# A fused attention and mixture-of-experts layer: attention's result is no longer turned and is divided on GpSimd, its rows of maxima are turned by VectorE and laid by DMA

## The chip, the cores and the metric

One core of a Trainium2 chip runs the whole layer. The metric is the device time of one execution in microseconds, as the median of several runs.

## The reference

One layer on 2048 tokens of width 256, in float32: an adaptive layer norm, latent attention with 16 heads, a residual, a second layer norm and a mixture of 32 experts. What matters here is the attention:

```python
q = rmsnorm(x @ q_a_w.T, q_a_ln) @ q_b_w.T          # 16 heads of 64 + 64 (rope)
ckv = x @ kv_a_w.T                                  # a latent c of 32 and one rope key of 64
kv = rmsnorm(c, kv_a_ln) @ kv_b_w.T                 # keys (64) and values (128) of each head
query, key = concat(q_nope, rope(q_pe)), concat(k_nope, rope(k_pe))
attn = softmax(query @ key.T / sqrt(128))           # over all 2048 keys
out = (attn @ v) reshaped to 2048 x 2048, @ o_w.T
x = x + ga * out
h = layernorm(x) * (1 + cb) + sb
x = x + gb * (routed experts, 6 of 32 for each token, and a shared expert of h)
```

## The kernel before, in words

The kernel is four blocks behind each other, with a barrier of all engines between: `mods_and_weights` (projections, keys, absorbed weights), `attention`, `mixture` (token loop, shared expert, routed experts) and `combine`.

**Attention** works in the latent space: keys and values of all heads are the 32 latent columns c, so a head's result is attn @ c, 32 numbers for a query, and `wov` (values' and output's weights in one) is applied in the mixture. The loop runs over 16 heads and two halves of the queries. A half head, number m = 2h + half, has 1024 queries, in two chunks c of 512 columns that sit on partitions 0 to 63 and 64 to 127, and 16 key tiles `kt` of 128. All five engines walk through it in an order written out by hand by `plan(g, ...)`, in eight groups g of two key tiles:

- **TensorE.** `score`: the products of a key tile with the queries, in five parts (high and low halves in f16) into one of two banks pairs `p_s`. The fifth part multiplies `kc_one` with `qc_lo`, whose row C = 32 (and row 96 for the second chunk) holds the negated maximum of each query, so the scores come out with the maximum taken off. In group g the scores of key tiles 2g + 2 and 2g + 3 are made, in group 7 those of tiles 0 and 1 of the next half head. `weigh`, at the end of each group: the weights of tiles 2g and 2g + 1 times the latent columns into `p_o`; the latent has a column of ones at C, so row C of p_o is the sum of the weights. `maximum`: ahead of time, for the next half head, rough scores (two parts) of 128 queries by 512 keys into one bank of a ring of three, 32 of them in groups 0 to 5. Also through the ring: `project_rope` at the end of group 5, `project_rest` at the end of group 6 (queries of the half head after the next), `turn` at the start of group 1 and `rows` late in group 6. Two matmuls on 64 partitions each, of the two chunks, run side by side; such a pair is the unit below.
- **ScalarE** takes the exponent of each p_s twice, as f32 (`prob`) and as f16 (`prob_hi`).
- **GpSimd** subtracts, `prob_lo` = prob - prob_hi, 16 times in a half head (L813).
- **VectorE** reduces each ring bank to 128 maxima (L885), and behind the last of them reduces those to `maxneg` (L888). It turns queries by the rope (`project_rope`, L856 to L864), splits them into f16 halves (`split`: qr_hi L870, qc_hi L872, qr_lo L874, qc_lo L876), and at the start of the next half head copies p_o out (`copy_out`, L901).

The ring's order is fixed: each user has a number (`use_of`), and bank number use mod 3; TensorE may start use n when use n - 3 has been given back (`ring_used`). The order within a half head is `EVENTS`: the maxima, with turn, rope, rows and rest between, 36 in all.

`turn` (before): att_t, the copied p_o (64 rows of each chunk, of which 33 count), is transposed by four matmuls with `ident` into a ring bank (L1004); VectorE takes the reciprocal of column C (L908) and writes the quotient, by tokens, into `cbar` (L910). `rows` (before): maxneg, 128 queries by 4 x 33 columns, is multiplied with `identr` into a ring bank (L996), and VectorE writes its two rows, divided by 1024, into qc_lo (L895, L896). SyncE's queue holds 129 loads of zeros into the table of expert rows (`expert_rows`), issued at the start of attention in one go, and the routing's constants.

**The mixture's token loop** goes over 16 tiles of 128 tokens: `turn_att` transposes a tile's 512 columns of cbar (L1617), ScalarE copies them to `ctb` (L1301), `project` multiplies with wov (L1626), VectorE adds x and takes the norm (L1393 to L1403), `turn_h` and `logits` follow; between them VectorE chooses experts for three groups of tiles and writes slots, and GpSimd scatters 96 times (L1280). The routed experts start when the last scatter has landed.

Of the kernel before, what the change touches and what calls it, by code (L numbers as in the profile page):

```python
# [15 lines left out]
ds = bass.ds  # L16
# [6 lines left out]
H = 16  # L23
# [23 lines left out]
STEPS_V = 2 * 9  # L47
# [10 lines left out]
BATCH = 2  # L58

# [30 lines left out]
def program(nc, a, out):  # L90

    top = ExitStack()
    with top:
# [14 lines left out]

        ranked_dram = nc.dram_tensor("ranked_out", [SLOT_TILES * P + TOPK * S, D], F32, kind="Internal").ap()

        att = ExitStack()
        with att:
# [8 lines left out]
            attention(nc, hT, weff, c_hi, c_lo, cosq, sinq, keys, ident, a, routing, slots_dram, cbar)  # L121
        ffn(nc, a, x, ident, mod, wov, cbar, routing, slots_dram, ranked_dram, out)


def mods_and_weights(nc, a, x, ident, ones, mod, wov, hT, weff, c_hi, c_lo, cosq, sinq, keys, cbar):

    st = ExitStack()
    with st:
# [62 lines left out]
        ld_wk = sem("ld_wk")  # L191
# [45 lines left out]
        def _(sp):  # L237
# [19 lines left out]
            sp.dma_start(wkz[:, :], a["wk"]).then_inc(ld_wk, 16)  # L257
# [281 lines left out]
        def _(pe):  # L539
# [130 lines left out]
            pe.wait_ge(ld_ov, 32)  # L670
# [3 lines left out]
            pe.wait_ge(ld_wk, 16)  # L674
# [11 lines left out]
def attention(nc, hT, weff, c_hi, c_lo, cosq, sinq, keys, ident, a, routing, slots_dram, cbar):  # L686

    st = ExitStack()
    with st:
# [19 lines left out]
        identr = sb("identr", P, F32R)  # L709
# [3 lines left out]
        maxneg = sb("maxneg", 4 * KR, F32R)  # L713
        att_t = sb("att_t", QC)
        recip = sb("recip", 8)
# [17 lines left out]
        zeroed = sem("zeroed")  # L733
        vec = sem("vec")
# [9 lines left out]
        def plan(g, first=False, more=True, after=True):  # L744

            rounds, at, done, open_max = [], [0, 0], list(BEGUN[g]), [False, False]
            while min(at) < SLOTS or any(open_max):
                now = []
                aside = {(1, 0): ("turn", not first), (6, 8): ("rows", more)}.get((g, len(rounds)))
                if aside and aside[1]:  # L750
                    now.append((aside[0], None, None, None))
# [15 lines left out]

        EVENTS = [what if c is None else (c, n) for g in range(len(MAX_AT)) for now in plan(g) for what, c, n, part in now
                  if c is None or (what == "max" and part == 1)]
# [3 lines left out]
        def use_of(m, what, first=False, more=True, after=True):  # L773

            place = EVENTS.index(what)
            if first and place < EVENTS.index("turn"):
                place += 1
            if not after and place > EVENTS.index("rope"):
                place -= 1
            if not more:  # L780
                place = -2
            return USES + USES * m + place, ring[place % RING]
# [66 lines left out]
        def _(v):  # L849
# [64 lines left out]
            def half_head(h, half, first=False, more=True, after=True):  # L914
                m = 2 * h + half
                state = (first, more, after)
                if not first:
                    copy_out(m - 1)
# [1024 lines left out]
```

## Time and profile before

| | us |
|---|---|
| median of 3 runs (lowest, highest) | 2001.39 (1996.66, 2005.92) |
| profiled execution, its own time | 2000.69 |
| its span, first to last instruction | 1998.7 |
| busy: TensorE | 1902.0 |
| busy: ScalarE | 1388.1 |
| busy: VectorE | 1352.5 |
| busy: GpSimd | 1348.7 |

Busy times are sums of instructions; matmuls are pipelined, so a busy TensorE need not be at its peak. Engines are named PE (TensorE), PEld (its weight loads), DVE (VectorE), ACT (ScalarE), POOL (GpSimd), SP (SyncE). A row of a list in order of time gives start, duration, engine, line, operation, tiles (out<-in) and, in brackets, how long the engine was idle before it and what released it; "x2" merges neighbours of one kind.

### The profile page before, as it was taken

What the parts mean: (1) busy time and instruction counts of PE and PEld (TensorE: products, weight loads), DVE (VectorE), ACT (ScalarE), POOL (GpSimd) and SP (SyncE); (2) the same over time, 40 slices, a digit from 0 to 9 for tenths busy, and PEclk for the clock granted to TensorE, in tenths of its full rate; (3) what the DMA queues carried; (4) which work ended last, traced back from release to release, by engine and by line L of the source; (5) the groups of instructions that cost most, each with busy time, mean ns of one, the idle gap of its engine ahead of it and who ended that gap; (6) DMA issues with size and microseconds to landing.
All of it is one profiled execution on the core that took longest, in us unless ns stands there. A gap on an engine that the chain in (4) does not pass through costs nothing. (4 is left out here: it accounts for less than half of the span.)

```text
span 1998.7 us, 44742 instructions
## 1 busy us (share of the span) xinstructions
PE 1902.0 (95%) x14050; PEld 1012.8 (51%) x14050; DVE 1352.5 (68%) x2858; ACT 1388.1 (69%) x1924; POOL 1348.7 (67%) x804
## 2 busy tenths in 40 slices
PE   8969999999999999999999999999898969999986
PEld 6723444444444444444444444444386647777765
DVE  5777777877777777777787777777165525555553
ACT  5616888888888888888888888888853235555543
POOL 2426888888888888888888888888936733333330
PEclk9969999999999999999999999999998979999998
DMA  6169990000000000000000000000012569999979
GB/s 244 48 263 406 407 376 0 0 0 0 0 0 0 0 0 0 0 0 0 0 0 0 0 0 0 0 0 1 1 60 98 210 201 352 350 353 349 347 266 294
DMA packets 87873, 231.12 MB, mean 116 GB/s; under 512 B 12048, under 2 KB 45072, under 8 KB 87696
## 3 DMA queue, kind: packets, MB, share of 16 engines
q1 hardware_dynamic: 77072, 200.32, 27.6%
q0 software_dynamic: 10752, 30.16, 4.0%
q8 instruction: 29, 0.48, 0.1%
q14 instruction: 20, 0.16, 0.0%
HBM read 126.33 MB, written 104.10 MB: 115 GB/s over the span
## 5 line engine op out<-in xcount | busy, mean ns | idle before, releaser
L813 POOL TENSOR_TENSOR prob_lo<-prob,prob_hi 128x1024 f16<-128x1024 f32 x512 | 1085.0, 2140 | 246.3 <-ACT prob_hi L836 246.3
L885 DVE TENSOR_REDUCE maxes<-ring 128x1 f32<-128x512 f32 x1024 | 645.2, 684 | 195.0 <-PE ring L987 187.2
L834 ACT ACTIVATE prob<-p_s,prob_scale 128x1024 f32<-128x1024 f32 x512 | 570.3, 1114 | 261.5 <-PE p_s L1021 260.1
L836 ACT ACTIVATE prob_hi<-p_s,prob_scale 128x1024 f16<-128x1024 f32 x512 | 570.2, 1114 | 0.0
L987 PE MATMUL ring<-kr_hi,qr_hi 64*128 64x512 f16 x1024 | 379.8, 386 | 13.7 <-DVE qc_hi L872 7.8
L987 PE MATMUL ring<-kc_pair,qc_hi 64*128 64x512 f16 x1024 | 375.7, 384 | 0.0
L1021 PE MATMUL p_s<-qr_lo,kr_hi 64*128 64x512 f16 x1024 | 292.9, 377 | 0.0
L1021 PE MATMUL p_s<-qr_hi,kr_lo 64*128 64x512 f16 x1024 | 283.0, 377 | 0.0
L1289 POOL DMA_INDIRECT ranked_out<-y,dest x128 | 122.7, 959 | 214.5 <-DVE y L1591 211.8
L1021 PE MATMUL p_s<-qr_hi,kr_hi 64*128 64x512 f16 x1024 | 250.4, 382 | 1.6 <-ACT prob_hi L836 1.5
L1021 PE MATMUL p_s<-qc_lo,kc_one 33*128 33x512 f16 x1024 | 248.2, 379 | 0.0
L1021 PE MATMUL p_s<-qc_hi,kc_pair 64*128 64x512 f16 x1024 | 237.3, 378 | 0.0
L1034 PE MATMUL p_o<-prob_hi,c_hi 128*64 128x512 f16 x1024 | 200.9, 389 | 4.1 <-POOL prob_lo L813 4.1
L1034 PE MATMUL p_o<-prob_lo,c_hi 128*64 128x512 f16 x1024 | 196.0, 379 | 0.0
L1034 PE MATMUL p_o<-prob_hi,c_lo 128*64 128x512 f16 x1024 | 195.9, 379 | 0.0
L1755 PE MATMUL bank<-w,rT 128*128 128x352 f32 x512 | 174.4, 463 | 2.3 <-ACT rT L1305 2.3
L987 PEld LDWEIGHTS ring<-kr_hi,qr_hi 64*128 64x128 f16 x1024 | 96.1, 94 | 132.5 <-issue 50.9
L1576 DVE TENSOR_TENSOR hid<-ex,bank 128x176 f32<-128x176 f32 x128 | 43.3, 338 | 150.2 <-ACT ex L1360 150.2
L1770 PE MATMUL bank<-w,hidT 88*128 88x256 f32 x512 | 131.9, 379 | 0.9 <-ACT hidT L1365 0.9
L1280 POOL DMA_INDIRECT expert_rows<-hall,slot x96 | 93.3, 972 | 56.5 <-issue 28.6
L1034 PEld LDWEIGHTS p_o<-prob_hi,c_hi 128*64 128x64 f16 x1024 | 57.2, 108 | 124.8 <-issue 63.9
L1305 ACT ACTIVATE rT<-bank,mcol 128x128 f32<-128x128 f32 x256 | 102.6, 452 | 25.0 <-PE bank L1747 24.8
(253 smaller groups left out, 2595.5 us busy)
## 6 DMA issues: line engine op xcount, KB each, us to landing
w<-in_experts SPq DMA_DIRECT2D x128, 608.0 KB, 5.4
expert_rows<-zeros SPq DMA_DIRECT2D x129, 544.0 KB, 7.8
rows<-expert_rows SPq DMA_DIRECT2D x128, 136.0 KB, 4.7
got<-ranked_out SPq DMA_DIRECT2D x16, 768.0 KB, 10.4
wqb<-in_wqb SPq DMA_DIRECT2D x8, 768.0 KB, 4.5
cbar<-in_woT SPq DMA_DIRECT2D x1, 2048.0 KB, 17.2
ranked_out<-y,dest POOLq DMA_INDIRECT x128, 5.2
out<-x SPq DMA_DIRECT2D x16, 128.0 KB, 4.4
```

Of the source, the lines that this page charges most:

```text
L813: gp.tensor_tensor(prob_lo[s % NB][:, :], prob[s % 2][:, :], prob_hi[s % NB][:, :], ALU.subtract).then_inc(lo_ready, 1)
L834: act.activation(prob[s % 2][:, :], p_s[s % 2][:, :], ACT.Exp, bias=prob_scale[:, :], scale=SCALE / W_SCALE)
L836: act.activation(prob_hi[s % NB][:, :], p_s[s % 2][:, :], ACT.Exp, bias=prob_scale[:, :], scale=SCALE / W_SCALE).then_inc(p_ready, 1)
L885: v.tensor_reduce(maxes[:, at:at + 1], bank[:, :], AX.X, ALU.max).then_inc(ring_used, 1)
L987: last = pe.matmul(bank[:, :], qq[half][b, j * P:(j + 1) * P], kk[b, kc * QC:(kc + 1) * QC], start=(part == 0), stop=(part == 1))
L1021: done = pe.matmul(p_s[kt % 2][:, c * QC:(c + 1) * QC], kk[b, kt * P:(kt + 1) * P], qq[half][b, :], start=(part == 0), stop=(part == len(P ...
L1034: last = pe.matmul(p_o[j * CP:(j + 1) * CP, :], cc[:, kt * CP:(kt + 1) * CP], pp[:, j * QC:(j + 1) * QC], start=(kt == 0 and part == 0), s ...
L1280: gp.indirect_dma_start(out=slots_dram[0:E * S, :], out_offset=bass.IndirectOffsetOnAxis(ap=slot[:, t * 8 + j:t * 8 + j + 1], axis=0), in_ ...
L1289: gp.indirect_dma_start(out=ranked_dram, out_offset=bass.IndirectOffsetOnAxis(ap=dest[u][:, :], axis=0), in_=y[u][:, :], in_offset=None).t ...
L1305: last = act.activation(dst[:, k * P:(k + 1) * P], src[:, k * P:(k + 1) * P], ACT.Identity, bias=mcol[:, DK + k:DK + k + 1], scale=mcol[:, ...
L1755: last = pe.matmul(p_g[u % 2][:, 0:2 * M], rT[u % 2][:, k * P:(k + 1) * P], w[u % U][:, k * 2 * M:(k + 1) * 2 * M], start=(k == 0), stop=( ...
L1770: last = pe.matmul(p_y[u % 2][:, 0:D], hidT[u % 2][:, k * P:(k + 1) * P], w[u % U][0:MH, WIN + k * D:WIN + (k + 1) * D], start=(k == 0), s ...
```

## The change

Attention's result stays as it comes out of p_o, 32 latent rows by queries, and `cbar` now holds it so (heads in rows, tokens in columns). copy_out writes one of two att_t; SyncE sends row C of both chunks to DRAM, fetches them as 128x8, VectorE inverts them, SyncE sends them back and spreads them over 32 rows of each chunk; GpSimd multiplies 96x512 in one piece behind the subtraction of key tile 10, and SyncE stores the two pieces in cbar. The mixture projects from cbar directly: turn_att and copy_turned go. For the last half head this chain runs beside the token loop, with VectorE in GpSimd's place. The negated maxima are divided by 1024 into f16, turned by VectorE in blocks of 32x32, and eight DMAs for each half head lay their pieces as rows of qc_lo; TensorE waits for them ahead of the fifth part of tile 0. The zeros are written five at a time, once in a half head, and the ring has a pause behind the first maximum and behind the rope. The semaphore of one early load is merged with another.

```diff
+        for what in (EVENTS[0], "rope"):
+            EVENTS.insert(EVENTS.index(what) + 1, "pause")
         USES = len(EVENTS)
+        assert USES % RING == 0
+        def uses_of(what):
+            return 2 if what in (EVENTS[0], "rope") else 1
...
+def send_sums(sp, k, scaling, done):
+    for c in range(2):
+        sp.dma_start(sums_dram[k:k + 1, c * QC:(c + 1) * QC],
+                     att_t[k % 2][c * CP + C:c * CP + C + 1, :]).then_inc(done, 16)
+def fetch_sums(sp, k, scaling, done):
+    sp.dma_start(sums[:, :], sums_dram[k:k + 1, :].rearrange("o (p j) -> (o p) j", p=P)).then_inc(done, 16)
+def send_recips(sp, k, scaling, done):
+    sp.dma_start(recips_dram[k:k + 1, :].rearrange("o (p j) -> (o p) j", p=P), sums[:, :]).then_inc(done, 16)
+def spread_recips(sp, k, scaling, done):
+    for c in range(2):
+        sp.dma_start(recip_wide[k % 2][c * CP:c * CP + C, :],
+                     recips_dram[k:k + 1, c * QC:(c + 1) * QC].to_broadcast([C, QC])).then_inc(done, 16)
+def send_rows(sp, peaks, qc_lo, done):
+    for c in range(2):
+        row = qc_lo[c * ROPE + C:c * ROPE + C + 1, :].rearrange("o (j b n) -> o j b n", j=4, b=4)
+        for b in range(4):
+            sp.dma_start(row[:, :, b, :], peaks[b * HALF + 4 * c:b * HALF + 4 * c + 4, :]).then_inc(done, 16)
+def store_heads(sp, k, scaling, cbar, done):
+    h, half = k // 2, k % 2
+    for c in range(2):
+        at = h // 4 * S + half * 2 * QC + c * QC
+        sp.dma_start(cbar[h % 4 * C:(h % 4 + 1) * C, at:at + QC],
+                     att_t[k % 2][c * CP:c * CP + C, :]).then_inc(done, 16)
...
+            for m in range(2):
+                sp.wait_ge(neg_ready, m + 1)
+                send_rows(sp, peaks, qc_lo[m], rows_in)
+            for k in range(2 * H - 1):
+                sp.wait_ge(o_copied, k + 2)
+                send_sums(sp, k, scaling, moved)
+                sp.wait_ge(moved, MOVES * k + 32)
+                fetch_sums(sp, k, scaling, moved)
+                sp.wait_ge(answered, 2 * k + 1)
+                send_recips(sp, k, scaling, moved)
+                sp.wait_ge(moved, MOVES * k + 64)
+                spread_recips(sp, k, scaling, moved)
+                clear(min(5 * k, BLANKS), min(5 * k + 5, BLANKS))
+                sp.wait_ge(answered, 2 * k + 2)
+                store_heads(sp, k, scaling, cbar, stored)
+                if k + 2 < 2 * H:
+                    sp.wait_ge(neg_ready, k + 3)
+                    send_rows(sp, peaks, qc_lo[k % 2], rows_in)
...
+            def scale(m, half):                                   # GpSimd
+                gp.wait_ge(moved, MOVES * m + MOVES)
+                gp.wait_ge(o_copied, m + 2)
+                gp.tensor_tensor(att_t[half][0:CP + C, :], att_t[half][0:CP + C, :], recip_wide[half][0:CP + C, :],
+                                 ALU.mult).then_inc(answered, 1)
...
+                    if s % 16 == 10 and (s > 16 or not first):
+                        scale(2 * h + s // 16 - 1, 1 - s // 16)
...
-                    v.tensor_reduce(maxneg[:, :].rearrange("p (j z) -> p j z", j=4)[:, :, 0:KR:C], by_tile, AX.X, ALU.max,
-                                    negate=True).then_inc(neg_ready, 1)
-                    v.wait_ge(neg_ready, m + 1)
+                    step(v.tensor_reduce(lowest[:, :].rearrange("p (c j) -> p j c", c=2), by_tile, AX.X, ALU.max, negate=True))
+                    step(v.tensor_scalar(maxneg[:, 0:8], lowest[:, :], 1.0 / MAX_SCALE, None, ALU.mult))
+                    if not early:
+                        v.wait_ge(rows_in, ROWS * m)
+                    v.transpose(peaks[:, :], maxneg[:, :]).then_inc(neg_ready, 1)
...
-            def rows(m, half, use, bank):
-            def turn(half, h, use, bank):
+            def copy_out(m, half):
                 v.wait_ge(o_mm, 16 * m + 16 + NB)
+                v.wait_ge(stored, 32 * (m + 1))
+                v.tensor_copy(att_t[half][:, :], p_o[:, :]).then_inc(o_copied, 1)
+            def invert(m):                                        # VectorE, at the start of group 2
+                v.wait_ge(moved, MOVES * m + 48)
+                v.reciprocal(sums[:, :], sums[:, :]).then_inc(answered, 1)
...
-                    pe.wait_ge(ring_used, rows_use + 1 + RING)
+                    pe.wait_ge(rows_in, ROWS * (m + 1))
...
-                    last = pe.matmul(p_y[t % 2][:, 0:D], ctb[t % 2][:, g * P:(g + 1) * P], wov[:, g * D:(g + 1) * D],
+                    last = pe.matmul(p_y[t % 2][:, 0:D], cbar[:, g * S + t * P:g * S + (t + 1) * P], wov[:, g * D:(g + 1) * D],
```

In the mixture SyncE runs the last half head's chain (`send_sums` to `spread_recips`) at its start, then the shared expert's loads, then `store_heads`; VectorE inverts at tile 2 and scales at tile 4, and TensorE waits for the store ahead of tile 8.

## Rows read from the trace of the kernel before

**Rows 1.** Windows by stage, attention: us, busy (x count) of each engine, clock, DMA.

```profile
190.00:1560.00 1370.00, 1350.86 (x11399) 622.95 (x11395) 1012.68 (x1749) 1087.00 (x1150) 1119.80 (x569) 0.99 0.10 40
```

**Rows 2.** TensorE in order of time, turn and rows: start, us, instruction.

```profile
813.78 0.66 PE L1004 MATMUL ring<-ident,att_t 128*128 128x128 f32 x4
...
814.37 0.39 PE L1021 MATMUL p_s<-qr_hi,kr_hi 64*128 64x512 f16 x2
...
841.54 0.43 PE L996 MATMUL ring<-identr,maxneg 128*33 128x128 f32 x4
...
841.90 0.39 PE L1021 MATMUL p_s<-qc_hi,kc_pair 64*128 64x512 f16 x2
```

**Rows 3.** TensorE in order of time, end of a half head.

```profile
846.02 0.38 PE L1021 MATMUL p_s<-qc_lo,kc_one 33*128 33x512 f16 x2
...
847.42 0.41 PE L1034 MATMUL p_o<-prob_hi,c_hi 128*64 128x512 f16 x2
...
848.84 0.39 PE L987 MATMUL ring<-kr_hi,qr_hi 64*128 64x512 f16 x1
```

**Rows 4.** VectorE in order of time, end of two half heads.

```profile
808.97 0.69 DVE L901 COPY att_t<-p_o 128x512 f32<-128x512 f32 x1 [0.60 <-DVE qc_lo L876]
...
837.89 0.19 DVE L888 TENSOR_REDUCE maxneg<-maxes 128x8 fp32r<-128x32 f32 x1
...
838.52 0.69 DVE L856 TENSOR_TENSOR qr_raw<-ring,cosq 128x512 f32<-128x512 f32 x1 [0.45 <-PE ring L967]
...
843.13 0.68 DVE L895 TENSOR_SCALAR qc_lo<-ring 1x512 f16<-1x512 f32 x1 [0.23 <-DVE qr_raw L864]
...
844.56 1.05 DVE L870 CAST qr_hi<-qr_raw 128x512 f16<-128x512 f32 x1
...
846.26 1.89 DVE L874 TENSOR_TENSOR qr_lo<-qr_raw,qr_hi 128x512 f16<-128x512 f32 x1
...
849.21 0.69 DVE L901 COPY att_t<-p_o 128x512 f32<-128x512 f32 x1 [0.23 <-DVE qc_lo L876]
```

**Rows 5.** GpSimd in order of time, the same half head.

```profile
832.80 4.22 POOL L813 TENSOR_TENSOR prob_lo<-prob,prob_hi 128x1024 f16<-128x1024 f32 x2 [0.34 <-ACT prob_hi L836]
...
843.20 4.40 POOL L813 TENSOR_TENSOR prob_lo<-prob,prob_hi 128x1024 f16<-128x1024 f32 x2 [1.20 <-ACT prob_hi L836]
```

**Rows 6.** TensorE in order of time, the fourth maximum of a half head.

```profile
810.32 0.39 PE L987 MATMUL ring<-kr_hi,qr_hi 64*128 64x512 f16 x1 [0.18 <-DVE maxes L885]
```

**Rows 7.** VectorE and GpSimd in order of time, kernel's start.

```profile
2.74 1.16 DVE L379 TENSOR_SCALAR ccol<-ccol 128x2 f32<-128x2 f32 x1 [2.74 <-ACT ccol L299]
...
2.08 3.65 POOL L274 MEMSET kc_one<- 1x2048 f16 x2
```

**Rows 8.** Instructions by line and shape: busy us, mean ns.

```profile
L1274 POOL TENSOR_TENSOR ws<-ws,mod 88x512 f32<-88x512 f32 x2 | 2.5, 1268 | 3.7 <-DMA ws<-in_experts 3.7
```

**Rows 9.** SyncE in order of time; DMA issues with us to landing.

```profile
295.16 0.44 SPq L798 DMA_DIRECT2D tokens<-in_tokens  x1
...
ccol<-in_c SPq DMA_DIRECT2D x1, 1.0 KB, 1.8
...
numbers<-in_numbers SPq DMA_DIRECT2D x1, 0.5 KB, 2.6
```

**Rows 10.** TensorE in order of time, first rows of all.

```profile
149.32 0.64 PE L996 MATMUL ring<-identr,maxneg 128*33 128x128 f32 x4 [1.18 <-DVE maxneg L888]
```

**Rows 11.** VectorE in order of time, end of attention.

```profile
1450.77 0.21 DVE L908 RECIPROCAL recip<-ring 128x8 f32<-128x8 f32 x1 [1.21 <-PE ring L1004]
```

**Rows 12.** TensorE, a window (columns as rows 1), and GpSimd, token loop.

```profile
1464.60 0.60 PE L1617 MATMUL bank<-ident,cbar 128*128 128x128 f32 x4
...
1465.03 1.25 PE L1626 MATMUL bank<-wov,ctb 128*128 128x256 f32 x5
...
1490.00:1505.00 15.00, 13.52 (x91) 12.25 (x91) 13.77 (x74) 7.13 (x20) 6.10 (x7) 1.00 0.17 62
...
1503.30 0.96 POOL L1280 DMA_INDIRECT expert_rows<-hall,slot  x1 [7.38 <-DVE slot L1477]
```

More of the change, by code:

```diff
@@ L58 @@
 BATCH = 2
+MOVES = 96
+ROWS = 128
 class Chain:
@@ L712, in attention @@
         maxes = sb("maxes", 2 * MX)
-        maxneg = sb("maxneg", 4 * KR, F32R)
-        att_t = sb("att_t", QC)
-        recip = sb("recip", 8)
+        lowest = sb("lowest", 8)
+        maxneg = sb("maxneg", HALF, F16)
+        peaks = sb("peaks", HALF, F16)
+        att_t, recip_wide, sums, sums_dram, recips_dram = scaling
         zeros = sb("zeros", 4 * RW)
@@ L770, in attention, with use_of @@
         MAXIMA = [(c, n) for g in range(len(MAX_AT)) for now in plan(g) for what, c, n, part in now if what == "max" and part == 1]
+        for what in (EVENTS[0], "rope"):
+            EVENTS.insert(EVENTS.index(what) + 1, "pause")
         USES = len(EVENTS)
-        def use_of(m, what, first=False, more=True, after=True):
+        assert USES % RING == 0
+        def uses_of(what):
+            return 2 if what in (EVENTS[0], "rope") else 1
+        def use_of(m, what):
             place = EVENTS.index(what)
[L776 to L781, printed above, removed]
             return USES + USES * m + place, ring[place % RING]
@@ L814, in _ @@
                                      ALU.subtract).then_inc(lo_ready, 1)
+                    if s % 16 == 10 and (s > 16 or not first):
+                        scale(2 * h + s // 16 - 1, 1 - s // 16)
+            head(0, first=True)
+            with gp.Fori(1, H) as h:
+                head(h)
         @block.scalar
@@ L914, in half_head @@
             def half_head(h, half, first=False, more=True, after=True):
                 m = 2 * h + half
-                state = (first, more, after)
                 if not first:
-                    copy_out(m - 1)
+                    copy_out(m - 1, 1 - half)
                 for g in range(len(MAX_AT)):
-                    for now in plan(g, first, more, after):
+                    if g == 2 and not first:
+                        invert(m - 1)
+                    for now in plan(g, more, after):
@@ L989, in maximum, with score @@
                 if part == 1:
-                    last.then_inc(ring_mm, 1)
-            def rows(m, use, bank):
-                pe.wait_ge(neg_ready, m + 1)
-                pe.wait_ge(ring_used, use + 1)
-                for j in range(4):
-                    last = pe.matmul(bank[0:KR, j * P:(j + 1) * P], maxneg[:, j * KR:(j + 1) * KR], identr[:, :],
-                                     start=True, stop=True)
-                last.then_inc(ring_mm, 1)
-            def turn(m, use, bank):
-                pe.wait_ge(o_copied, m + 2)
-                pe.wait_ge(ring_used, use + 1)
-                for b in range(4):
-                    last = pe.transpose(bank[:, b * P:(b + 1) * P], att_t[:, b * P:(b + 1) * P], ident[:, :])
-                last.then_inc(ring_mm, 1)
+                    last.then_inc(ring_mm, uses)
             issued = {}
-            def score(c, kt, part, m, half, rows_use):
+            def score(c, kt, part, m, half):
                 issued[part] = issued.get(part, 0) + 1
@@ L1313, in _ @@
             act.wait_ge(col_ready, 1)
-            for t in range(2):
-                copy_turned(t)
             act.wait_ge(pads, 1)
@@ L1612, in _ @@
         def _(pe):
[L1613 to L1619 removed]
             def project(t):
[L1622 removed]
+                if t == T // 2:
+                    pe.wait_ge(stored, 64 * H + 64)
+                if t == 0:
+                    pe.wait_ge(col_ready, 1)
                 if t >= 2:
@@ L1681, in _ @@
             last.then_inc(col_mm, 1)
-            for t in range(2):
-                turn_att(t)
-            pe.wait_ge(col_ready, 1)
             for t in range(T + 3):
```

188 lines of the change are left out of this document (88 added, 100 removed).

## The prediction

> **What bounds the kernel now.** I read the windows by stage first, then the pages of TensorE and VectorE through one half head in order of time, then GpSimd's and SyncE's queues beside it. In the attention stage TensorE is busy for 1351 of 1370 us at a granted clock of 0.99 (2.4 GHz) [rows 1]; no other engine is above 1120. So an instruction taken from TensorE there is worth its time, 30-odd times over, if nothing else then ends the half head. The reader should therefore look for what is nearly late beside TensorE. VectorE's list gives it: behind the last maximum of a half head come the rope, the split into halves and the copy of p_o, and that copy starts 0.37 us after TensorE has begun the next half head (849.21 against 848.84) [rows 3, 4]; in every second half head, where the loop turns round, VectorE sits idle for 0.60 instead of 0.23 ahead of it (808.97) [rows 4], so there it is 0.37 later, 0.74. The first reduction follows the copy and gives its bank back 1.35 us after the copy's start: 808.97 + 1.35 = 810.32, where TensorE is seen waiting for it [rows 4, 6]. TensorE wanted that bank, for the fourth maximum, eight pairs of 0.22 in, 1.76 against 0.74 + 1.35 = 2.09: 0.33 lost in one half head of two, 0.2 on average. GpSimd runs its subtractions in pairs of 2.1 us, started by ScalarE [rows 5].
>
> **Who holds whom.** In VectorE's tail, the cast qr_hi takes 1.05 us and the two-input qr_lo 1.89, where the rope's first product of as many columns, from PSUM, takes 0.69. GpSimd's pair runs from 843.20, for 4.40 us, to 847.60: qr_hi ends at 845.61, just where the first of the pair ends, and qr_lo at 848.15, just after the second [rows 4, 5]. So these instructions are held until a GpSimd operation ends. It also holds the smallest ones: a tensor_scalar over 128x2 numbers started at 2.74 and took 1.16 us, to 3.90, while GpSimd's first of two memsets of 1.82 us each, from 2.08, ended at 3.90 [rows 7]. A tensor_reduce in SBUF is not held: 0.19 us with GpSimd busy (837.89) [rows 4].
> The Trainium skill (SBUF — State Buffer, section SBUF: two separate sides) states this as an exclusive lock on a port pair that VectorE and GpSimd share, taken by a GpSimd operation or by a VectorE one that has two SBUF inputs or runs in a two-port mode, the loser waiting for the whole instruction; the trace agrees, with 1.16 us for 128x2 numbers. By that rule the change's scaling of the 128x8 maxima would be held like them; it is the rival "missed gap" below, priced there from rows.
>
> **The change, part by part** (us; positions as in the half head that ends at 848.84).
> *Out of TensorE.* The four transposes of turn: 813.78 to 814.37, 0.59. The four small multiplications of rows: 841.54 to 841.90 and a change of shape, 0.40 [rows 2]. Together 0.99 per half head, on the bound.
> *Out of VectorE.* turn's reciprocal and product, and rows' two writes of 0.69; the split could begin at 843.13 instead of 844.56 [rows 4].
> *Onto GpSimd.* One multiplication 96x512 f32 per half head, behind the subtraction of key tile 10. Price: at least half a subtraction, 4.22/4 = 1.06 [rows 5]; the nearest row, an f32 product of 512 columns, says 1.27 [rows 8]; I take 1.25. GpSimd then works 16 x 2.1 + 1.25 = 35 of 40 us, and key tile 11 comes 1.25 later; its subtraction ends at 832.80 + 2.08 + 1.25 + 2.13 = 838.26, and TensorE weighs tile 11 after 838.9. Hidden, except in the last half head, where there are no maxima and TensorE waits for GpSimd: +1.3 once.
> *Onto VectorE, behind the last maximum.* The reduction (0.19, ending at 838.08 as now), then a tensor_scalar 128x8, then a transpose of 128x32 f16. The tensor_scalar asks at 838.12. Like the small one of [rows 7] it is held to the end of the running subtraction, tile 11's, 838.26, and gets in: 838.4. The transpose is nowhere in the trace; I take 0.25, between the 0.19 of the small reduction and 0.69 of a 512-column operation, and not held; peaks is there at 838.7 and the rope is only 0.2 late. (The Trainium skill, VectorE: DVE Perf Modes, section The three transpose paths, gives 311 ns for a 128x128 transpose; with it peaks would be there at 838.75.)
> *Rows by DMA.* SyncE has by then issued store_heads (the multiplication ends at 836.2) and waits for neg_ready. Eight issues at 0.44 plus a gap of some 0.04 [rows 9]: the last starts at 838.85 + 7 x 0.48 = 842.2. Small loads landed in 1.8 and 2.6 [rows 9]; with 2.4 the rows are in at 844.6. TensorE needs them at 846.02 - 0.40 = 845.6 [rows 3]. Hidden, by 1.0 us.
> *The sums' way.* copy_out ends about 1.8 into the half head; two sends (0.9 and 2.4), a fetch (0.4 and 2.4) put them at 8 at most, and VectorE's reciprocal stands behind the tenth maximum, near 9.8. The two further transfers end near 15, GpSimd asks at 26. The five clears a half head (SyncE queue) lie between. All hidden; if the sums came 2 us later VectorE's maxima would wait, and TensorE behind them.
> *What then ends the half head.* the rope ran from 838.52 to 842.90, 0.23 ahead of the row at 843.13 [rows 4]. It now starts at 838.7, and its last sum, with two SBUF inputs, meets tile 13's subtraction (838.4 + 2 x 2.1 = 842.6): it ends at 843.2. GpSimd's next pair starts at 843.20, as now, because ScalarE, not TensorE's rows, sets it. So qr_hi, freed from 844.56, is held to 845.6 all the same, qr_lo to 848.15, and the copy starts at 849.21 as before. The 1.4 us taken from VectorE are lost in the lock. TensorE begins the next half head at 848.84 - 0.40, plus 0.05 for tile 15's subtraction (847.60, wanted at 848.09 - 0.40): 848.5. And the ring now skips a bank after the first maximum: the third maximum, not the fourth, waits for the first reduction. It wants to start six pairs of 0.22 in (0.22 from the six pairs and a change between 846.02 and 847.42 [rows 3]), at 849.8, and gets the bank at 849.21 + 1.35 = 850.56: 0.75 of waiting, 1.1 in every second half head, 0.95 on average against 0.2.
> Per half head: -0.99 + 0.05 + 0.95 - 0.2 = -0.2; 30 of them, -6.
> The merged semaphore of wkz and ScalarE's dropped wait on the turn cost and give nothing: neither is the last wait anywhere.
> *Prologue.* The first rows have no cover: maxneg is there at 149.3, TensorE turned the rows in 0.64 [rows 10] and VectorE wrote them in 1.4, so 151.4. By DMA: 0.4 for the two new instructions, 7 x 0.48, 2.4 and two hand-overs, 155.7. +4.3, and a TensorE that has stood still, say +5 (bounds 3.5 and 7).
> *End of attention.* The last turn's way, 1.21 of waiting, 0.21 and the product [rows 11], goes: -1.5.
> *Mixture.* turn_att is 0.43 per tile on TensorE (1464.60 to 1465.03), which runs there without a gap; from tile 11 on VectorE is busy for 13.8 of 15 us and takes over as bound [rows 12]: 11 tiles, 4.7, and two turns with their copies ahead of the loop, 1.3; VectorE's new reciprocal and scaling give back some 0.5: -5.5. It reaches the end because GpSimd's scatters, without a gap behind 1503.30 [rows 12], follow the slots that VectorE makes. Four transfers and the store of the last half head must be through by tile 8, some 20 us in; 16 to 19 are needed.
> **Sum:** -6 + 1.3 + 5 - 1.5 - 5.5 = -6.7. The profiled execution took 2000.7 (the median of the runs is 2001.4, 0.7 above it): 1994.
>
> **Rivals.**
> *Full gain, 1968.* VectorE's tail is not held: qr_hi slips in ahead of the pair at 843.20, or the pair comes later. Then the copy follows TensorE at once, the third maximum waits 0.15, and a half head gives 0.99 + 0.2 - 0.15 = 1.05; 31.5 in all, and -0.7 for the rest. For it: only 0.1 us separate the sum's end at 843.2 and the pair. Against it: if qr_hi gets in, qr_lo pushes the second subtraction of the pair by 0.6, and TensorE's last weighing waits for that.
> *Missed gap, 2037, slower.* The tensor_scalar of the maxima comes 0.1 us behind the end of tile 11's subtraction instead of before it, or the transpose is held as well: then it waits for tile 12's, to 840.4. It decides at a multiplication of 1.11 us (832.80 + 2.08 + 1.11 + 2.13 = 838.12); 1.06 and 1.27 are the bounds. peaks at 840.7 puts the last row at 846.6, 1.0 late. The rope starts 2.1 late, and its tail, held by the next operations, copies near 850.6, when TensorE starts at 849.4 and wants the third maximum at 850.7: it comes at 851.95 to 852.3, 1.45 on average. Per half head -0.99 + 1.0 + 1.45 - 0.2 = +1.25; +37.5, -0.7.
> *Slow transfers, 2025.* A landing above 3.4 instead of 2.4 makes TensorE wait for the rows; each us beyond costs 31. The rows behind SyncE's other issues are then late too. For it: 64-byte pieces are not in the trace; against it: nothing else is on the queues then.
>
> **Chances.** The forecast 0.45 (own range 1984 to 2004, from the prologue's bounds and 0.3 per half head), full gain 0.17, missed gap 0.28, slow transfers 0.10. About 0.5%, 10 us, is what a measurement of this kernel can tell. Faster: full gain and four tenths of the forecast, 0.35; slower: missed gap and most of the slow transfers, 0.36; the same 0.29. The range goes from the full gain with 5 to spare to the missed gap with 3: 1963 to 2040.
>
> **What will show it.** Copies of p_o 40.2 apart on average (39.2 for the full gain, 41.5 for the missed gap); GpSimd's 31 products at 1.25; the tensor_scalar 128x8 at under 0.3 (2 if missed); TensorE's third maximum waiting for VectorE; qc_lo's DMAs landing before the fifth part of tile 0. What would make it wrong: the order of VectorE and GpSimd within 0.1 us, on which three of the four cases turn.

## The result and the profile after

The changed kernel takes 2042.52 us (2038.61 to 2045.06, 8 runs) against 2001.48 before: a ratio of 1.0204, interval [1.0189, 1.0219]. It is slower by 41 us. The forecast was 1994 with a range up to 2040; what came is the rival "missed gap", which had been given 2037 and 0.28. The profiled execution took 2043.36, its span is 2041.5, 42.8 more than before.

The windows by stage, attention (columns as in [rows 1], whose row of before this answers to):

```profile
190.00:1560.00 1370.00, 1295.69 (x10971) 570.31 (x10968) 1035.27 (x1616) 1076.23 (x1112) 1140.48 (x571) 0.99 0.17 63
```

In as many microseconds TensorE is now busy for 55 us less: it waits. The list of waits of TensorE between 190 and 1450 us says for what (us in total, times, longest):

```profile
PE p_s L1085 <- DMA qc_lo<-peaks: 30.4, 30, 1.4
PE ring L1066 <- DVE maxes L978: 22.3, 29, 1.0
```

Thirty half heads, and in each two waits: 1.0 for the rows, 0.7 for the first reductions. Before the change there is none for rows, and the reductions cost 2.7 us in all. To see what makes them, read the end of one half head in order of time, first TensorE (start, us, instruction; the answer to [rows 3]):

```profile
871.53 0.39 PE L1085 MATMUL p_s<-qc_lo,kc_one 33*128 33x512 f16 x2 [1.06 <-DMA qc_lo<-peaks]
...
874.35 0.39 PE L1066 MATMUL ring<-kr_hi,qr_hi 64*128 64x512 f16 x1
...
876.70 0.39 PE L1066 MATMUL ring<-kr_hi,qr_hi 64*128 64x512 f16 x1 [0.58 <-DVE maxes L978]
```

The fifth part of tile 0 could have started at 870.31 and starts at 871.53; the next half head begins at 874.35; its third maximum stands still for 0.58. VectorE beside it (the answer to [rows 4]):

```profile
862.63 0.19 DVE L981 TENSOR_REDUCE lowest<-maxes 128x8 f32<-128x32 f32 x1
862.85 2.25 DVE L982 TENSOR_SCALAR maxneg<-lowest 128x8 f16<-128x8 f32 x1
865.23 0.21 DVE L985 STREAM_TRANSPOSE peaks<-maxneg 128x32 f16<-128x32 f16 x1
...
869.04 1.58 DVE L957 TENSOR_TENSOR qr_raw<-qr_raw,rot 128x512 f32<-128x512 f32 x1
870.77 2.12 DVE L963 CAST qr_hi<-qr_raw 128x512 f16<-128x512 f32 x1
...
875.36 0.69 DVE L990 COPY att_t<-p_o 128x512 f32<-128x512 f32 x1 [0.33 <-DVE qc_lo L969]
```

A tensor_scalar over eight columns lasts 2.25 us. All that follows it is late: counted from the end of the small reduction (862.82, and 838.08 before), the rope starts 2.1 later than before the change (2.55 instead of 0.44), and the copy of p_o, although two writes have gone from ahead of it, 1.4 later (12.5 instead of 11.1). GpSimd (the answer to [rows 5]) and, below it, ScalarE's exponents of key tiles 12 and 15 (prob_hi, the later of the two that a subtraction needs):

```profile
859.63 1.27 POOL L893 TENSOR_TENSOR att_t<-att_t,recip_wide 96x512 f32<-96x512 f32 x1
860.86 4.22 POOL L901 TENSOR_TENSOR prob_lo<-prob,prob_hi 128x1024 f16<-128x1024 f32 x2
...
867.94 4.66 POOL L901 TENSOR_TENSOR prob_lo<-prob,prob_hi 128x1024 f16<-128x1024 f32 x2 [0.55 <-ACT prob_hi L930]
874.15 2.13 POOL L901 TENSOR_TENSOR prob_lo<-prob,prob_hi 128x1024 f16<-128x1024 f32 x1 [1.55 <-ACT prob_hi L930]
```

```profile
861.34 1.11 ACT L930 ACTIVATE prob_hi<-p_s,prob_scale 128x1024 f16<-128x1024 f32 x1
...
868.75 1.12 ACT L930 ACTIVATE prob_hi<-p_s,prob_scale 128x1024 f16<-128x1024 f32 x1
```

The row of 860.86 is the subtractions of tiles 11 and 12, 2.1 each: tile 11's ends at 862.99. The tensor_scalar asked at 862.85, ahead of that, and yet ended at 865.10, with tile 12's. Over the whole run its duration is (shortest, median, longest):

```profile
L982 DVE TENSOR_SCALAR maxneg<-lowest x32: 171/2253/2260, 149.3 to 1443.3; 128x8 f16<-128x8 f32 x32
```

Only the first of the 32, in the prologue where GpSimd has nothing to do, took the 0.17 that it takes by itself. One, of the first half head, took 1.83, the other thirty 2.25.

### The profile page after: what moved, and what is told of

It is laid out like the page before. It is cut to its first block and busy times, and to the rows that moved or that the text cites. A ratio compares the mean times of both kernels' runs of the same rounds, so it can differ in the third digit from the quotient of the medians.

```text
span 2041.5 us, 43975 instructions
## 1 busy us (share of the span) xinstructions
PE 1879.7 (92%) x13730; PEld 983.1 (48%) x13730; DVE 1396.7 (68%) x2826; ACT 1383.5 (68%) x1908; POOL 1396.2 (68%) x837
## 5 line engine op out<-in xcount | busy, mean ns | idle before, releaser
L1085 PE MATMUL p_s<-qr_hi,kr_lo 64*128 64x512 f16 x1024 | 294.4, 378 | 0.0
L1085 PE MATMUL p_s<-qr_lo,kr_hi 64*128 64x512 f16 x1024 | 288.3, 377 | 0.0
L1085 PE MATMUL p_s<-qc_lo,kc_one 33*128 33x512 f16 x1024 | 243.5, 380 | 38.9 <-DMA qc_lo<-peaks 38.9
L1085 PE MATMUL p_s<-qc_hi,kc_pair 64*128 64x512 f16 x1024 | 248.2, 378 | 0.0
L1085 PE MATMUL p_s<-qr_hi,kr_hi 64*128 64x512 f16 x1024 | 245.3, 382 | 1.6 <-ACT prob_hi L930 1.6
```

Source lines behind the costliest of these rows:

```text
L1085: done = pe.matmul(p_s[kt % 2][:, c * QC:(c + 1) * QC], kk[b, kt * P:(kt + 1) * P], qq[half][b, :], start=(part == 0), stop=(part == len(P ...
```

## The experiments

The spacing is the mean of the thirty distances between VectorE's copies of p_o, from the first to the 31st, in the profiled execution; "first" is when the first of them starts. Each ratio is to runs of the kernel before on the same chip (medians 2001.5 to 2004.5).

| kernel | median us | ratio to before, interval | spacing | first |
|---|---|---|---|---|
| before | 2001.5 | | 40.35 | 202.8 |
| the change | 2042.5 | 1.0204 [1.0189, 1.0219] | 41.50 | 211.1 |
| e1, two products | 2042.6 | 1.0212 [1.0184, 1.0241] | 41.57 | 211.1 |
| e2, no scaling | 1996.8 | 0.9977 [0.9963, 0.9991] | 40.10 | 207.7 |
| e3, pause later | 2036.3 | 1.0169 [1.0142, 1.0197] | 41.36 | 210.5 |
| e4, four transfers | 2121.3 | 1.059 [1.0557, 1.0624] | 44.34 | 208.8 |
| e5 = e2 + e3 | 1989.8 | 0.9923 [0.9901, 0.9946] | 39.88 | 208.8 |
| e6, six products | 2049.5 | 1.0244 [1.0222, 1.0266] | 41.66 | 213.4 |
| e7, rows by TensorE | 1984.5 | 0.9913 [0.9893, 0.9934] | 39.88 | 200.8 |
| e8, GpSimd waits | 2001.3 | 0.9986 [0.9976, 0.9996] | 40.23 | 210.6 |
| e9, no product | 2043.5 | 1.0199 [1.0179, 1.0219] | 41.47 | 214.0 |
| e10 = e8 + e3 | 1995.7 | 0.9962 [0.995, 0.9974] | 40.00 | 206.3 |
| e11 = e5 + e4 + later maxima | 1979.9 | 0.9893 [0.9873, 0.9912] | 39.78 | 204.2 |
| e12 = e7 + later maxima | 1986.6 | 0.993 [0.9911, 0.9947] | 40.00 | 200.7 |

**e1, two products.**

```diff
-                gp.tensor_tensor(att_t[half][0:CP + C, :], ..., ALU.mult).then_inc(answered, 1)
+                for part in range(2):
+                    cols = slice(part * QC // 2, (part + 1) * QC // 2)
+                    last = gp.tensor_tensor(att_t[half][0:CP + C, cols], ..., ALU.mult)
+                last.then_inc(answered, 1)
```

> GpSimd's product of 96x512 is made in two pieces of 256 columns, nothing else. That is more work for GpSimd (1.27 us becomes about 1.5), so the subtraction of key tile 11 ends about 0.25 later. Theory A (missed gap): the tensor_scalar over 128x8 takes 2.25 us because it asks 0.1 us ahead of the end of that subtraction, too short before it to be let in; with the end 0.25 later it gets in, lasts 0.4 to 0.6, the rows land 1.7 earlier, TensorE no longer waits for them (1.0 per half head goes), the copies of p_o stand about 40.3 apart instead of 41.5, and the time is 2006 (1998 to 2014), faster for doing more. Theory B (SyncE's way: eight issues of 0.62 instead of the 0.48 that I had set make the rows late, and GpSimd's product is one more load): the wait for the rows stays at about 1.0 or grows by 0.2, 2042 to 2050.

No change in the time, so theory A as I had put it falls. The two pieces cost only 0.14 more (1.41 together), the tensor_scalar now asked 0.27 ahead of the end of tile 11's subtraction, and it lasted 2.39, still to the end of tile 12's. Theory B's numbers fit (TensorE waits 35.1 us in all for the rows, 1.17 a half head); e2 decides against it.

**e2, no scaling.**

```diff
-W_SCALE = 64.0
+W_SCALE = 16.0
...
-                step(gp.memset(kc_one[c * ROPE + C:c * ROPE + KR, :], MAX_SCALE))
+                step(gp.memset(kc_one[c * ROPE + C:c * ROPE + KR, :], 1.0))
...
-                    step(v.tensor_reduce(lowest..., by_tile, AX.X, ALU.max, negate=True))
-                    step(v.tensor_scalar(maxneg[:, 0:8], lowest[:, :], 1.0 / MAX_SCALE, None, ALU.mult))
+                    step(v.tensor_reduce(maxneg[:, 0:8]..., by_tile, AX.X, ALU.max, negate=True))
```

> The tensor_scalar goes: the last reduction writes negated maxima in f16 at once, and the row of constants that TensorE multiplies them with is 1 instead of 1024; for that the scale of the weights is 16 instead of 64. Theory A (missed gap): VectorE's transpose starts 2.25 us earlier, the rows land ahead of the fifth part of tile 0, the wait of 1.0 goes, the rope starts 2.2 earlier, and the copy of p_o is back at about 0.8 after the start of the half head; copies 40.2 apart, 1998 (1990 to 2006). Theory B (SyncE's way alone): the same 2.25 for the rows, but the tail of VectorE is held by GpSimd's pair as before and its copy comes no earlier: TensorE gets 1.2 ahead of the rows and gives it back at the third maximum, 2035 to 2043.

1996.8 and 40.10 apart: 46 us come back with one instruction of 0.17 us. The list of VectorE in this run, the end of a half head:

```profile
838.55 0.19 DVE L980 TENSOR_REDUCE maxneg<-maxes 128x8 f16<-128x32 f32 x1
838.87 0.21 DVE L983 STREAM_TRANSPOSE peaks<-maxneg 128x32 f16<-128x32 f16 x1
...
844.01 2.27 DVE L962 CAST qr_hi<-qr_raw 128x512 f16<-128x512 f32 x1
...
846.92 1.90 DVE L966 TENSOR_TENSOR qr_lo<-qr_raw,qr_hi 128x512 f16<-128x512 f32 x1
...
849.97 0.69 DVE L988 COPY att_t<-p_o 128x512 f32<-128x512 f32 x1 [0.33 <-DVE qc_lo L968]
```

Nobody waits for the rows any more. The tail is held by GpSimd's pair as it was before the change (qr_hi 2.27, where it was 1.05 [rows 4], and qr_lo 1.90), and the first reduction is waited for by TensorE 22.8 us in all, 0.76 a half head.

**e3, pause later.**

```diff
-        for what in (EVENTS[0], "rope"):
+        SKIPS = (EVENTS[5], "rope")
+        for what in SKIPS:
```

> The ring's pause stands behind the sixth maximum instead of the first, nothing else. The third maximum then no longer waits for the first reduction (TensorE idle for 0.6 to 1.0 there); the fourth does, 0.44 us later in TensorE's list. Theory C (the pause is what the loss comes from): the whole 0.8 per half head comes back, 2018. Theory A (the late tail of VectorE is the loss, and the pause only moves the place of the wait): 0.44 or less per half head, 2029 (2027 to 2036).

2036.3: 6 us, 0.14 a half head; the intervals of the two kernels just overlap. The wait for the first reduction is 20.3 us in all instead of 22.3; it has moved to the fourth maximum. Theory A, at the low end of what it can give, 0.3 above its range.

**e4, four transfers.**

```diff
-    for c in range(2):
-        row = qc_lo[c * ROPE + C:c * ROPE + C + 1, :].rearrange("o (j b n) -> o j b n", j=4, b=4)
-        for b in range(4):
-            sp.dma_start(row[:, :, b, :], peaks[b * HALF + 4 * c:b * HALF + 4 * c + 4, :]).then_inc(done, 16)
+    rows = qc_lo[C:ROPE + C + 1:ROPE, :].rearrange("c (j b n) -> c j b n", j=4, b=4)
+    for b in range(4):
+        sp.dma_start(rows[:, :, b, :], peaks[b * HALF:b * HALF + 8, :]).then_inc(done, 16)
```

> The rows go in four DMAs of eight pieces each instead of eight of four: 2.5 us of issues instead of 5.0, so they land about 2.4 earlier and TensorE does not wait for them. Theory A (the late tail of VectorE sets the start of the next half head): the copy of p_o does not move, TensorE is 1.2 earlier and waits that much longer for the third maximum; copies still about 41.5 apart, 2036 to 2043, and 5 less in the prologue's one uncovered transfer is the most to be had (2.4). Theory B (the rows' way is the bound): the wait of 1.0 to 1.2 goes from 30 half heads, 2006 to 2012.

2121.3, 79 us more than the change, which neither theory had. The wait for the rows is gone (from 30.4 us to nothing), so TensorE makes the scores of tile 0 of the next half head earlier, and ScalarE and GpSimd follow. VectorE, GpSimd and TensorE in this run:

```profile
874.16 2.14 DVE L966 TENSOR_TENSOR qr_lo<-qr_raw,qr_hi 128x512 f16<-128x512 f32 x1
```

```profile
873.63 4.65 POOL L900 TENSOR_TENSOR prob_lo<-prob,prob_hi 128x1024 f16<-128x1024 f32 x2 [0.39 <-ACT prob_hi L929]
```

```profile
877.18 0.39 PE L1065 MATMUL ring<-kr_hi,qr_hi 64*128 64x512 f16 x1 [1.99 <-DVE qc_lo L968]
...
879.20 0.61 PE L1065 MATMUL ring<-kr_hi,qr_hi 64*128 64x512 f16 x1 [0.99 <-DVE maxes L977]
```

GpSimd's subtraction of that tile starts at 873.63, 0.53 ahead of qr_lo, and holds it: 2.14 instead of the 0.68 of the change, where the same subtraction came later. The second maximum then waits 1.99 for the bank of qc_lo (the pause has put it next in the ring) and the third 0.99 for its own, and behind these TensorE's matmuls take 0.61 to 0.63 instead of 0.38: its granted clock in the attention stage is 0.96 of 2.4 GHz instead of 0.99. (The next tile's exponent ended at 875.48, behind qr_lo's asking, so qr_lo got in after one subtraction.) So I read the late rows of the change as a cover: there GpSimd stands idle for 1.55 us ahead of its row of 874.15, just where VectorE needs it to.

**e5, both.** The edits of e2 and e3.

> The edits of two earlier runs together: no scaling of the maxima by itself, and the pause behind the sixth maximum. In the run without scaling TensorE is idle for 0.76 per half head at the third maximum, for the first reduction. With the pause moved that wait falls to the fourth maximum, 0.44 later in TensorE's list. Theory A (VectorE's late copy of p_o is the bound of a half head's start, the pause only shows it): 0.2 to 0.44 per half head, 1984 to 1991. Rival (the pause itself cost the 0.76): 1974.

1989.8 and 0.22 a half head: theory A.

**e6, six products.** As e1, with six pieces.

> GpSimd's product in six pieces instead of one, nothing else. Two pieces made it 0.14 longer and the tensor_scalar over 128x8, which then asked 0.25 ahead of the end of tile 11's subtraction, was still held to the end of tile 12's. Six should make it 0.7 longer (1.97), so that it asks 0.8 ahead. Theory A1 (a waiting VectorE instruction is let in between two GpSimd instructions that are both ready if it has asked for long enough: the rope's sum was, having asked 0.9 ahead): the tensor_scalar lasts 1.0, the rope starts 1.2 earlier, TensorE does not wait for the rows, 2000 to 2012, although GpSimd does 22 us more. Theory A2 (it is never let in while the next GpSimd instruction is ready, the sum got in for another reason): the tensor_scalar lasts 2.9, everything is 0.7 later, 2055 to 2070.

2049.5; A1 falls, A2's mechanism holds, its time was 5.5 too high at the least: the rope's sum behind it took 1.00 instead of 1.59. VectorE, GpSimd and ScalarE (tile 12's exponent):

```profile
867.00 2.98 DVE L985 TENSOR_SCALAR maxneg<-lowest 128x8 f16<-128x8 f32 x1
```

```profile
865.73 4.22 POOL L904 TENSOR_TENSOR prob_lo<-prob,prob_hi 128x1024 f16<-128x1024 f32 x2
```

```profile
865.49 1.11 ACT L933 ACTIVATE prob_hi<-p_s,prob_scale 128x1024 f16<-128x1024 f32 x1
```

The tensor_scalar stood there from 867.00; tile 11's subtraction ended at 867.86, and tile 12's followed it at once: 2.98 us for 0.17 of work. So it is not for how long one has asked. But tile 12's exponent had ended at 866.60, ahead of the tensor_scalar. In the change it is the same: 862.45 against 862.85. And where VectorE was let in between two subtractions, the second one's exponent was later than VectorE: the rope's sum asked at 869.04, tile 15's exponent ended at 869.87, the sum ended at 870.62. That gave theory A3, that the lock goes to whoever asked first; e8 and e9 test it.

**e7, rows by TensorE.** The part of the change that concerns the rows is undone (the functions `rows` of before on TensorE and VectorE), the rest stays; one pause:

```diff
+                if (g, len(rounds)) == (6, 8) and more:
+                    now.append(("rows", None, None, None))
...
-        for what in (EVENTS[0], "rope"):
-            EVENTS.insert(EVENTS.index(what) + 1, "pause")
+        SKIP = EVENTS[5]
+        EVENTS.insert(EVENTS.index(SKIP) + 1, "pause")
```

> One part of the change alone: attention's result unturned, its product on GpSimd and the mixture as changed; but the rows of negated maxima are made by TensorE and written by VectorE as before the change, with one pause behind the sixth maximum. So TensorE has 0.59 less per half head than before the change, VectorE no tensor_scalar that can miss a gap. Theory A (VectorE's tail, held by GpSimd's pair, keeps the copy of p_o where it was before the change, and the fourth maximum waits for what TensorE gained): a half head as long as before, 40.4; the mixture's gain of 3 to 5 is what is left, 1995 to 2000. Rival (TensorE is the bound, 0.59 comes back whole): 39.8, 1976 to 1982.

1984.5, between the two: spacing 39.88, so 0.47 of turn's 0.59 come back, and TensorE waits only 4.1 us in all for reductions. Against e3, whose first pause stands at the same place (it has a second one behind the rope), the rows' way by VectorE and DMA costs 51.8 us (2036.27 - 1984.47).

**e8, GpSimd waits.**

```diff
...
                     gp.wait_ge(p_ready, n + 3)
+                    if s % 16 == 12 and (s < 16 or more):
+                        gp.wait_ge(neg_ready, 2 * h + s // 16 + 2)
```

> Ahead of key tile 12's subtraction GpSimd waits until VectorE has turned the maxima, nothing else; the tensor_scalar and its scaling stay. Theory A3 (the lock goes to whoever asked first: tile 12's subtraction was ready, its exponent ended 0.4 ahead of the tensor_scalar, so the tensor_scalar came second however early before the end it asked; with GpSimd made to wait it gets in): the tensor_scalar lasts 0.3, GpSimd's tile 12 starts 0.6 later and hides it, the rows are not waited for, 1997 to 2004, like the run without scaling. Rival (GpSimd, at 35 of 40 us, cannot give 0.6 in each half head: TensorE waits for it at weighing): 2012 to 2025.

2001.3: a wait added to an engine that works 35 us of 41 takes 41 us off the whole. The tensor_scalar is never held (longest 0.173). VectorE, then GpSimd:

```profile
843.60 0.17 DVE L985 TENSOR_SCALAR maxneg<-lowest 128x8 f16<-128x8 f32 x1
```

```profile
841.62 2.13 POOL L903 TENSOR_TENSOR prob_lo<-prob,prob_hi 128x1024 f16<-128x1024 f32 x1
844.20 4.22 POOL L903 TENSOR_TENSOR prob_lo<-prob,prob_hi 128x1024 f16<-128x1024 f32 x2 [0.46 <-DVE peaks L988]
```

GpSimd idles 0.46 ahead of tile 12 (12.7 us in all), and TensorE waits 2.0 us in all for a subtraction.

**e9, no product.**

```diff
-                gp.tensor_tensor(att_t[half][0:CP + C, :], ..., ALU.mult).then_inc(answered, 1)
+                gp.sem_inc(answered, 1)
```

> GpSimd's product is left out (the division of attention's result is not made in the first 31 half heads), its semaphore is counted up all the same. Theory A3: tile 11's subtraction ends 1.25 earlier, but tile 12's is then started as soon as its exponent is there, 0.2 ahead of the tensor_scalar, which is held to its end: 1.9 to 2.0 instead of 2.25, and 0.2 to 0.3 per half head plus 1.3 in the last are all that the product cost: 2032 to 2038. Rival (the product puts tile 11's subtraction in the way, and without it the tensor_scalar is free): 0.2 for the tensor_scalar, 1990 to 2000.

2043.5. Without the product, which leaves attention's result undivided, the tensor_scalar is still held (median 1.83), by tile 12's subtraction alone; the product was not what stood in its way, and it costs nothing that can be measured, less than the 4 to 10 us that I had put on it. TensorE's wait for the rows does fall, from 30.4 us in all to 18.1, but 10.3 come back as a wait for the bank of qc_lo. One half head, VectorE, GpSimd and ScalarE (tile 13's exponent):

```profile
866.56 1.83 DVE L981 TENSOR_SCALAR maxneg<-lowest 128x8 f16<-128x8 f32 x1
```

```profile
866.24 4.22 POOL L900 TENSOR_TENSOR prob_lo<-prob,prob_hi 128x1024 f16<-128x1024 f32 x2 [0.76 <-ACT prob_hi L929]
```

```profile
867.04 1.12 ACT L929 ACTIVATE prob_hi<-p_s,prob_scale 128x1024 f16<-128x1024 f32 x1
```

Here the tensor_scalar is not passed. Tile 12's subtraction had started 0.32 ahead of it and ended at 868.36; tile 13's exponent ended at 868.16, behind the tensor_scalar's asking, and the tensor_scalar ended at 868.39, ahead of tile 13's subtraction. So one and the same instruction was let in between two subtractions where it had asked first (e9, all 31 half heads) and was passed where it had asked second (the change, e1, e3, e4, e6): theory A3. One rival is not tested. Wherever VectorE was let in ahead of a subtraction that was ready by then, this had become ready at most 0.34 us ahead of the running one's end, and wherever VectorE was passed, at least 0.53 us ahead; a rule by that lead would fit as well. Against it: in both cases the trace has the next subtraction start some 0.04 us ahead of that end, so it stood ready in both.

**e10, GpSimd waits and pause later.**

> The wait of GpSimd for the turned maxima and the pause behind the sixth maximum, together. Theory A3: as without scaling and with the pause moved, 1988 to 1994. Rival (GpSimd's wait costs TensorE at the weighing what the rows gain): 2005 to 2018.

1995.7, 2 above theory A3's range and clear of the rival's.

**e11, later maxima and four transfers**, on e5, with e4's edit besides:

```diff
-        MAX_AT = (MORE, LESS, MORE, MORE, LESS, MORE, NONE, NONE)
+        MAX_AT = (((3, 6, 8), (5, 7, 9)), LESS, MORE, MORE, LESS, MORE, NONE, NONE)
```

> No scaling and the pause behind the sixth maximum, as in an earlier run (1989.8, copies of p_o 39.88 apart), and two edits more: the first six maxima of a half head stand up to three score slots later in TensorE's order, so that the fourth maximum, which waited 0.33 to 0.8 for the first reduction, asks 0.44 later; and the rows go in four transfers instead of eight. Theory A (VectorE's tail is the bound at the start of a half head, and TensorE can spend the time on scores): 39.5 apart, -11, and up to -2.4 from the one uncovered set of rows in the prologue, none elsewhere since nobody waits for the rows now: 1974 to 1981. Rivals: the last of the six maxima now come too close together and VectorE's reductions end the group instead, 1988 to 1994; or the four transfers do the harm here that they did with the scaling in place (79 us), over 2000.

1979.9, the fastest version: 1.1% below before, 3.1% below the change. The sum came out, its parts not: 4.6 us in the prologue (first copy 204.2 instead of 208.8) and only 0.1 a half head. TensorE now waits for no reduction at all in the loop, and for subtractions 5.8 us in all, so what is left is its own list. The four transfers, which cost 79 us in e4, do no harm here: on e5 nobody waits for the rows, so they take no wait away. The tail is still held (qr_hi 2.27, qr_lo 1.89), but by the pair of tiles 14 and 15; qr_lo ends at 840.40, and tile 0's subtraction starts behind it, at 840.44. No run has the four transfers on e5 by themselves.

**e12, later maxima**, on e7, the same line.

> The kernel with the rows by TensorE (1984.5, copies 39.88 apart) with the first six maxima up to three score slots later. There TensorE waits only 0.14 per half head for a reduction, so TensorE itself is the bound: at most 4 less, 1980 to 1985. If the maxima are now too close together: 1986 to 1992.

1986.6, spacing 40.00 instead of 39.88: no gain there, and a time in the second range; the intervals of e7 and e12 overlap, so they do not show a loss.

## Why the prediction missed

The step that failed is this one: "Like the small one of [rows 7] it is held to the end of the running subtraction, tile 11's, 838.26, and gets in: 838.4." The first half is right, the second is not: the tensor_scalar took 2.25 us, to the end of tile 12's subtraction, where 0.3 was forecast. A VectorE instruction that waits for the lock does not get in at the end of the running GpSimd instruction, if the next one of GpSimd was ready before VectorE asked. In [rows 7] the next one was the second memset, which a semaphore chains to the end of the first; in [rows 4, 5] qr_hi asked at 844.56, and tile 15's exponent ended at 845.13. Both times VectorE had come first, so I could not see the difference, and took it for a rule. e6 (asked 0.86 ahead, not let in), e8 (GpSimd made to come second, let in at once) and e9 (VectorE first, let in ahead of tile 13's) show it. The trace of before had the row that I should have looked for, GpSimd's:

```profile
837.78 4.22 POOL L813 TENSOR_TENSOR prob_lo<-prob,prob_hi 128x1024 f16<-128x1024 f32 x2 [0.76 <-ACT prob_hi L836]
```

Tile 12's subtraction starts there at 837.78, so its inputs were ready 0.34 us ahead of the 838.12 at which I let the tensor_scalar ask; with tile 11's moved back by the product, it stood ready behind it.

The Trainium skill (SBUF — State Buffer, section SBUF: two separate sides) says that of the two, the one that starts first has the port pair for its whole instruction and the other is fully blocked; the trace agrees in the blocking, and shows that the blocked one can be passed again: 2.98 us in e6 is longer than any single subtraction (2.13, and 2.58 at most in the change, where VectorE holds one).

The rival "missed gap" then came close to how it was worked out: copies 41.50 apart (41.5 forecast), the wait for the rows 1.22 (1.0), the rope late by 2.1. Its terms fit less well than its sum, so that the sum came so near is partly luck: in the half head shown the third maximum starts at 876.70, behind a pair that started at 875.53 and takes 0.22, so it was 0.95 late and not 1.45. Its condition was wrong, too. I let it hang on a product of less than 1.11 us; the product takes 1.27, longer ones (e1, e6) are missed as well, and so is none at all (e9, where tile 12's subtraction has started before the tensor_scalar asks). So it did not turn on "the order of VectorE and GpSimd within 0.1 us", but on the 0.40 us by which tile 12's exponent came first (862.45 against 862.85), and 0.28 was too low: nothing in the rows was against it.

The rest, by the forecast's terms:

- *Prologue* +5: the first fifth part starts at 155.93 instead of 151.57, +4.4. The first copy is late by another 3.9, which the rival had not counted. The tensor_scalar is held there too (1.83, into a subtraction that was already running, as in e9). From the first fifth part to the first copy it takes 51.2 before, 55.2 in the change and 57.4 in e9; without the hold 51.9 in e2 and 54.1 in e8. So the hold may give a part of the 3.9, but how much stays open. The granted clock between 150 and 215 us differs too: 0.93 of 2.4 GHz before, 0.89 in the change, e8 and e9, 0.90 in e2.
- *Per half head* +1.25 in the rival: 41.50 - 40.35 = +1.15, times thirty 34.5. *Last half head* +1.3: +0.8, and not from the product (36.34 there without it, 36.39 with).
- *End of attention and mixture* -7: from the last copy to the second lot of scatters it is 50.1 instead of 54.4, -4.3. The turn's end gave its share (last copy to the first sum with x: 5.5 instead of 8.7). The tiles did not: at first they are 2.35 apart, as 2.78 - 0.43 says, but VectorE is the bound already in tiles 5 to 7, where it chooses the first group's experts, and not only from 11: between 1508.40 and 1519.30 it is busy for 9.93 of 10.9, with TensorE at 8.38. Those tiles are 4.28 and 4.15 apart, as before (4.12 and 4.16), and the next two, behind a wait of 1.6 of TensorE for VectorE's choice, are 3.34 and 2.97 apart instead of 2.39 and 2.70. From the first sum with x to tile 11's the gain is 1.35, not 4.7.

```profile
1503.71 0.42 DVE L1448 TENSOR_TENSOR x<-bank,x 128x256 f32<-128x256 f32 x1 [0.60 <-PE bank L1691]
...
1506.06 0.42 DVE L1448 TENSOR_TENSOR x<-bank,x 128x256 f32<-128x256 f32 x1 [0.73 <-PE bank L1691]
```

```profile
1508.40:1519.30 10.90, 8.38 (x47) 7.44 (x48) 9.93 (x44) 5.30 (x12) 2.49 (x2) 0.94 0.19 77
```

- *The sum*: 4.4 + 3.9 + 34.5 + 0.8 - 4.3 = 39.3; the scatters take 0.6 longer and the stretch from the last scatter to the end 392.5 instead of 389.6. The difference of the spans is 42.8. That last stretch is between 388 and 394 in the profiles of all these kernels, whose code there is the same; where its 3 us come from stays open.
- *What then ends the half head*: right, and shown by e2, where the gap cannot be missed. The 1.4 us taken from VectorE are lost in the lock (the copy starts 0.88 behind TensorE, 849.97 against 849.09; 0.7 forecast), copies 40.10 apart against 40.2, 1996.8 against 1994. *The pause*: the wait that I charged to it, 0.95, is there (0.76), but most of it would be there without it, at the fourth maximum: moving the pause gives 0.14 (e3) and 0.22 (e5), not 0.75.
- *Rows by DMA*: each issue takes 0.57 and 0.05 between, 0.62 instead of 0.48; the last lands within 1.65 of its start instead of 2.4. The two errors cancel: 6.1 us from the first issue to TensorE's start (865.47 to 871.53), 5.8 forecast. "Slow transfers" fell.

```profile
865.47 4.98 SPq L727 DMA_DIRECT2D qc_lo<-peaks  x8
```

## What to carry to other kernels

Where VectorE and GpSimd share the lock, look not only at what runs when a small instruction asks, but at what stands ready behind it: an instruction of 0.17 us on the critical path can wait for the running one of 2.1 and then be passed by the next. The cure is to make the long engine come second (a wait on it, e8), or to use an instruction that is not held (e2); less work on it did nothing here (e9). And a wait on the bound engine can be the cover for another one's work: taking it away alone (e4) made the kernel 79 us slower, while the same edit did no harm in e11, where there was no such wait to take away.

## What the hardware showed that I had not expected

- The order of the lock, above: GpSimd's next instruction, if its inputs were there first, goes ahead of a VectorE instruction that has waited up to 0.86 us.
- Not held, with GpSimd busy: a tensor_reduce that writes f16 (0.19, 838.55 in e2) and the transpose of 128x32 f16 (0.21).
- An issue of four 64-byte pieces on SyncE takes 0.57, one of eight pieces 0.50, where a plain load took 0.44 [rows 9].
